# Moving five PSUM copies in a two-layer attention kernel, and another way through its first stage

### What does this kernel compute?

```python
def _L0_xattn_ref(query, key, value, mask, wq, bq, wk, bk, wv, bv, wo, bo):   # 16 heads of 16
    def proj(x, w, b):
        y = jnp.einsum('bsh,oh->bso', x, w) + b
        return y.reshape(B, -1, N_HEADS, KEY_SIZE).transpose(0, 2, 1, 3)
    q, k, v = proj(query, wq, bq), proj(key, wk, bk), proj(value, wv, bv)
    scores = jnp.einsum('bhqd,bhkd->bhqk', q, k) / np.sqrt(KEY_SIZE)
    scores = jnp.where(mask[:, None, :, :], scores, -1000000000.0)
    x = jnp.einsum('bhqk,bhkd->bhqd', jax.nn.softmax(scores, axis=-1), v)
    return jnp.einsum('bsh,oh->bso', x.transpose(0, 2, 1, 3).reshape(B, -1, H), wo) + bo
...
def _L1_xattn_ref(queries, keys, values, attn_bias, Wq, Wk, Wv, Wp):          # 16 heads of 64
    scores = jnp.einsum('bhqd,bhkd->bhqk', q, k) * D_MODEL ** (-0.5) + attn_bias
    out = jnp.einsum('bhqk,bhkd->bhqd', jax.nn.softmax(scores, axis=-1), v)
    return out.transpose(0, 2, 1, 3).reshape(B, Sq, H * Dv) @ Wp.T
...
# x: 2 x 512 x 256, ctx: 2 x 1024 x 256
x = x + jnp.tanh(g_xattn[0]) * _L0_xattn_ref(_layernorm(x), ctx, ctx, mask, ...)
x = x + jnp.tanh(g_ffn[0]) * _L0_ffn_ref(_layernorm(x), L0_ffn_ternary_weight, ...)
x = x + jnp.tanh(g_xattn[1]) * _L1_xattn_ref(_layernorm(x), ctx, ctx, fside, ...)
x = x + jnp.tanh(g_ffn[1]) * _L1_ffn_ref(_layernorm(x), gate_w, up_w, down_w, ...)
```

### What does the change do?

Layer 1, on ScalarE: at five of the sixteen heads (t = 3, 5, 7, 9 and 13) the copy of a block of values out of the score bank stands ahead of the exponential of head t + 2, where it stood behind it.

The first stage. Before, TensorE wrote the queries of 16 heads, with each pair's 32 features repeated four times down the partitions, by 128 matmuls with 32 columns of weights, upon a bias written by one matmul with the identity for each half. After, one bias matmul (ones by a diagonal tile of the bias) and two matmuls with the tokens as weights give all 256 query features of the 128 tokens; ScalarE copies each half with four repetitions into SBUF, and TensorE turns it by four transposes. Both halves stand ahead of the first key features, where the second half stood behind them. The weights of the queries are loaded ahead of those of the keys. The second half of the second key features goes to the second score bank and is made ahead of the first scores, and VectorE takes its low part ahead of all maxima, where it took both low parts between the maxima. The high part of the value weights goes from GpSimd to ScalarE, and GpSimd makes the low parts of the late context earlier and the mask's bias later.

```diff
...
         ctx_lo = sb("ctx_lo", [P, DC, SK], F32R)
         with ExitStack() as here:
-            sb("before_ctxT", [P, 2, SK], stack=here)
+            ones = sb("ones", [2 * DIM0, P], stack=here)
+            q0_bias = sb("q0_bias", [2 * DIM0, PAIRS, 2 * DIM0], stack=here)
+            sb("before_ctxT", [P, 2 * SK - 3 * P], stack=here)
             ctx = sb("ctxT", [P, DC, SK], stack=here)
         probs = sb("probs", [P, NB, SK])
...
         with ExitStack() as here:
+            q0_four = sb("q0_four", [P, PAIRS, 4, 2 * DIM0], stack=here)
             wk0_hi = sb("wk0_hi", [P, DC, P], F32R, here)
             wv0_hi = sb("wv0_hi", [P, DC, D], F32R, here)
             wq0_sb = sb("wq0", [P, DC, D], stack=here)
...
             return st.enter_context(nc.semaphore(name))
         G = {n: sem("s_" + n) for n in (
-            "warm", "clock", "wk0part", "wv0hi", "wv0lo", "maskbias", "zeroed", "identbf", "tanh", "var", "sd", "xn", "xnT", "dve",
+            "warm", "clock", "ones", "q0bias", "q0tokens", "q0four", "wk0part", "wv0hi", "wv0lo", "maskbias", "zeroed", "identbf", "tanh", "var", "sd", "xn", "xnT", "dve",
...
         def keys_bank0(c, half):
-            return ps_s[:, 0, half * 512:(half + 1) * 512] if c == 0 else (ps_o, ps_j)[half][:, :]
+            if c == 0:
+                return ps_s[:, 0, half * 512:(half + 1) * 512]
+            return ps_s[:, 1, 0:512] if half else ps_o[:, :]
+
+        def keys_made0(c, half):
+
+            return 2 * c + half + 1
         def copier(L, t, half):
...
                 sp.dma_start(T[name][tuple([slice(None)] * len(T[name].shape))], loads[name]).then_inc(LD[name], 16)
-            for name in ("x", "cols", "wk0", "wq0"):
+            for name in ("x", "cols", "wq0", "wk0"):
                 load(name)
             for half in range(2):
                 keys = slice(half * 512, (half + 1) * 512)
...
                 if c:
                     sp.dma_start(T["rows"][:, :], rows.partition_broadcast(P)).then_inc(LD["rows"], 16)
                     load("w_tern")
-                sp.wait_ge(G["k0hi"], 2 * c + 2)
+                sp.wait_ge(G["k0hi"], keys_made0(c, 1))
                 for i in range(P // w):
                     p = c * (P // w) + i
                     for at, src in ((0, k0_hi), (2 * w, k0_hi), (w, k0_lo)):
                         if src is k0_lo:
-                            sp.wait_ge(G["k0lo"], 2 * c + 2)
+                            sp.wait_ge(G["k0lo"], keys_made0(c, 1))
                         sp.dma_start(k0[at:at + w, p, :].bitcast(F32),
                                      src[i * w:(i + 1) * w, c, :].bitcast(F32)).then_inc(K0S[p], 16)
             load("wo0")
...
         def _(pool):
             pool.memset(clock[:, :], 1.0).then_inc(G["clock"], 1)
             pool.memset(warm[:, :], 1.0).then_inc(G["warm"], 1)
+            pool.memset(ones[:, :], 1.0).then_inc(G["ones"], 1)
             pool.memset(v0[:, :, :, :], 0.0).then_inc(G["zeroed"], 1)
             pool.wait_ge(LD["ident"], 16)
             pool.tensor_scalar(ident_bf[:, :], T["ident"][:, :], 1.0, 0.0, ALU.mult, ALU.add
...
             for i in (2, 3):
                 raw, hi, _ = part_tiles(i)
                 pool.tensor_scalar(hi, raw, 1.0, 0.0, ALU.mult, ALU.add).then_inc(G["parthi1"], 1)
-            pool.wait_ge(LD["wv0"], 16)
-            pool.tensor_scalar(wv0_hi[:, :, :], wv0_sb[:, :, :], 1.0, 0.0, ALU.mult, ALU.add).then_inc(G["wv0hi"], 1)
+            split(2)
             pool.wait_ge(G["wv0hi"], 1)
             pool.tensor_tensor(wv0_lo[:, :, :], wv0_sb[:, :, :], wv0_hi[:, :, :].bitcast(F32), ALU.subtract
                                ).then_inc(G["wv0lo"], 1)
+            split(3)
             pool.wait_ge(LD["mask"], 16)
             pool.tensor_scalar(mask_bias[:, :], mask_u8[:, :], -MASKED, MASKED, ALU.mult, ALU.add
                                ).then_inc(G["maskbias"], 1)
-            split(2)
-            split(3)
             pool.wait_ge(G["q0lo"], 4)
...
         def _(pe):
             def second_keys0(half):
-                keys, bank, name = slice(half * 512, (half + 1) * 512), keys_bank0(1, half), "oj"[half]
-                free(name)
-                former[name] = G["k0lo"], 3 + half
+                keys, bank = slice(half * 512, (half + 1) * 512), keys_bank0(1, half)
+                if half == 0:
+                    former["o"] = G["k0lo"], keys_made0(1, 0)
                 terms = [(w[:, c, :], k[:, c, keys]) for w, k in (
                     (wk0_hi, ctx_hi), (wk0_lo[:, :, P:D], ctx_hi), (wk0_hi, ctx_lo)) for c in range(DC)]
                 pe.wait_ge(G["parthi1" if half else "parthi"], 2)
...
                 if t >= 2:
                     pe.wait_ge(s["max"], t - 1)
                 else:
-                    pe.wait_ge(G["k0lo"], 2)
+                    pe.wait_ge(G["k0lo"], keys_made0(t, 1))
                 pe.wait_ge(K0S[p], 48)
                 pe.wait_ge(G["q0lo"], 1 + h + 2 * (p // 4))
                 for half in range(2):
...
                                    stop=(c == DC - 1))
                 mm.then_inc(G["k0"], 1)
-            def bias_queries0(half):
-
-                bias = bq_sb[:, 4 * half:4 * half + 4].unsqueeze(2).to_broadcast([P, 4, P])
-                pe.matmul(ps_t[:, half, :].rearrange("p (n q) -> p n q", q=P), T["ident"][:, :], bias,
-                          start=True, stop=False, skip_group_check=True)
-
-            def project_queries0(half):
-
-                w = 2 * DIM0
-                for i in range(4):
-                    for c in range(DC):
-                        at = (4 * half + i) * w
-                        for r in range(P // w):
-                            mm = pe.matmul(ps_t[r * w:(r + 1) * w, half, i * P:(i + 1) * P],
-                                           wq0_sb[:, c, at:at + w], xnT[:, c, :],
-                                           start=False, stop=(c == DC - 1), skip_group_check=True)
-                mm.then_inc(G["q0"], 1)
+            def turn_queries0(half):
+                pe.wait_ge(G["q0four"], half + 1)
+                of = q0_four[:, 4 * half:4 * half + 4, :, :].rearrange("p n r d -> p (n r d)")
+                turn(ps_t[:, half, :], columns(of), T["ident"][:, :]).then_inc(G["q0"], 1)
             def raise_clock(n, bank=ps_t[:, 1, 0:P]):
...
             pe.wait_ge(LD["ident"], 16)
             pe.wait_ge(G["xn"], 1)
             turn(ps_o, columns(xn), T["ident"][:, :]).then_inc(G["turn_x"], 1)
-            pe.wait_ge(LD["cols"], 16)
-            for half in range(2):
-                bias_queries0(half)
-            raise_clock(CLOCK[4], ps_j[:, 0:P])
+            pe.wait_ge(G["ones"], 1)
+            pe.wait_ge(G["q0bias"], 1)
+            pe.matmul(ps_j[:, 0:D], ones[:, :], q0_bias[:, :, :].rearrange("p n d -> p (n d)"), start=True, stop=False)
+            raise_clock(CLOCK[4])
             pe.wait_ge(LD["wq0"], 16)
             pe.wait_ge(G["xnT"], 1)
-            project_queries0(0)
+            for c in range(DC):
+                mm = pe.matmul(ps_j[:, 0:D], xnT[:, c, :], wq0_sb[:, c, :], start=False, stop=(c == DC - 1))
+            mm.then_inc(G["q0tokens"], 1)
+            for half in range(2):
+                turn_queries0(half)
             pe.wait_ge(LD["wk0"], 16)
             first_keys0(0)
             first_keys0(1)
-            project_queries0(1)
             pe.wait_ge(G["wk0part"], 2)
             second_keys0(0)
             fill(L0, ("V", 0, 0))
+            second_keys0(1)
             def project_out0(g):
                 pe.wait_ge(S["l0"]["attn"], g + 1)
...
                                  stop=(g == L0.groups - 1))
             def meanwhile0(t):
-                if t == 0:
-                    second_keys0(1)
                 if t == 1:
                     fill(L0, ("V", 0, 1))
             attention0(meanwhile0)
...
                 act.activation(warm[:, tables[0]:tables[0] + 1], warm[:, 0:1], function)
             def high_keys0(c, half):
-                act.wait_ge(G["k0"], 2 * c + half + 1)
+                act.wait_ge(G["k0"], keys_made0(c, half))
                 keys = slice(half * 512, (half + 1) * 512)
                 act.activation(k0_hi[:, c, keys], keys_bank0(c, half), ACT.Identity, bias=bk_sb[:, c:c + 1]
                                ).then_inc(G["k0hi"], 1)
...
                 raw, hi, _ = part_tiles(i)
                 act.wait_ge(LD[context_of(PARTS[i][2])], 16)
                 act.activation(hi, raw, ACT.Copy).then_inc(G["parthi"], 1)
+
+            def copy_queries0(half):
+                act.wait_ge(G["q0tokens"], 1)
+                pairs = ps_j[:, half * P:(half + 1) * P].rearrange("p (n d) -> p n d", n=4)
+                act.activation(q0_four[:, 4 * half:4 * half + 4, :, :],
+                               pairs.unsqueeze(2).to_broadcast([P, 4, 4, 2 * DIM0]), ACT.Copy).then_inc(G["q0four"], 1)
             act.wait_ge(G["warm"], 1)
             load_table(ACT.Sqrt)
...
```

(31 more changed lines are left out.)

### What did one profiled run look like?

The page is one execution under the profiler, slowest core; times in us unless marked ns, Lnnn a source line. Parts: engine busy times, 40 slices in busy tenths (PEclk is TensorE's granted clock), DMA queues, the critical chain, the costliest instruction groups (busy, mean ns, idle before and its releaser), DMA issues.

```text
span 187.9 us, 4482 instructions; the slowest of 8 cores (186.1 to 187.9 us)
## 1 busy us (share of the span) xinstructions
PE 176.5 (94%) x1786; PEld 147.5 (78%) x1786; DVE 140.6 (75%) x321; ACT 118.2 (63%) x208; POOL 57.7 (31%) x68
## 2 busy tenths in 40 slices
PE   7989999999989999999999999999999998988793
PEld 7657789777767789888897888978889897785682
DVE  2336798988897897883849888575848997595992
ACT  4254589998965146379456586575855786486430
POOL 8029200008435910000002635528133383300000
PEclk9999999999999999999999999999999999999999
DMA  2953869999369500000000000000004100000000
GB/s 60 196 210 79 201 178 232 235 330 303 131 195 246 232 3 0 0 3 0 2 0 3 0 0 5 0 0 3 2 0 157 70 2 3 0 3 0 0 3 28
DMA packets 4452, 14.65 MB, mean 78 GB/s; under 512 B 848, under 2 KB 1360, under 8 KB 3536
## 3 DMA queue, kind: packets, MB, share of 16 engines
q1 hardware_dynamic: 4288, 14.30, 26.7%
q10 hardware_dynamic: 144, 0.07, 0.1%
HBM read 11.09 MB, written 0.13 MB: 60 GB/s over the span
## 4 chain that ended last, share of the span: by engine, by line
PE 65%; DVE 20%; issue 5%; DMA 5%; ACT 3%; SPq 1%; DVEq 0%; ACTq 0%
PE ps_t L557 10%; PE ps_o L669 9%; PE ps_j L540 7%; PE ps_s L618 6%; DMA t_ctxT<-ctxT_dram 5%; DVE t_probs L1154 3%; PE ps_s L600 3%; PE ps_s L551 3%; PE ps_t L551 3%; PE ps_s L540 3%; PE ps_s L725 2%; PE ps_t L835 2%; PE ps_o L540 2%; PE ps_o L529 2%; PE ps_j L529 2%
## 5 line engine op out<-in xcount | busy, mean ns | idle before, releaser
L918 ACT ACTIVATE t_probs<-t_probs,t_negmax 128x1024 f32<-128x1024 f32 x32 | 36.8, 1150 | 17.9 <-DVE t_negmax L1154 17.8
L930 ACT ACTIVATE t_pt<-ps_t 128x512 f32<-128x512 f32 x49 | 27.4, 599 | 5.2 <-PE ps_t L557 5.0
L557 PE MATMUL ps_t<-t_ident,t_probs 128*128 128x128 f32 x224 | 30.0, 274 | 0.4 <-DVE t_pt L1174 0.4
L557 PEld LDWEIGHTS ps_t<-t_ident,t_probs 128*128 128x128 f32 x224 | 25.6, 140 | 4.6 <-issue 1.0
L456 POOL TENSOR_SCALAR t_rec_wide<-t_rec 128x128 f32<-128x128 f32 x12 | 4.7, 388 | 58.6 <-DVE t_rec L1161 26.6
L669 PE MATMUL ps_o<-t_pt,t_v 128*64 128x128 f32 (+1 forms) x416 | 21.5, 277 | 1.0 <-ACT t_v L1025 0.6
L1154 DVE CUSTOM_DVE_ANT_0 t_probs<-ps_s,t_mask_bias 128x1024 f32<-128x1024 f32 x16 | 19.4, 1219 | 3.3 <-PE ps_s L600 3.2
L669 PEld LDWEIGHTS ps_o<-t_pt,t_v 128*64 128x64 f32 (+1 forms) x416 | 16.7, 124 | 5.6 <-issue 4.2
L1154 DVE CUSTOM_DVE_ANT_0 t_probs<-ps_s,t_fside 128x1024 f32<-128x1024 f32 x16 | 19.4, 1216 | 2.0 <-PE ps_s L618 2.0
L483 POOL TENSOR_TENSOR t_w_fp<-t_w_fp,t_wblk 128x512 bf16<-128x512 bf16 x12 | 12.7, 1059 | 25.6 <-DVE t_w_fp L1396 25.6
L750 PE MATMUL ps_t<-t_clock 128*128 128x128 bf16 x218 | 14.9, 236 | 2.8 <-POOL t_clock L407 1.0
(11 more groups left out here) (270 smaller groups left out, 435.5 us busy)
## 6 DMA issues: line engine op xcount, KB each, us to landing
t_w_raw<-w_ff_dram SPq DMA_DIRECT2D x3, 1024.0 KB, 12.3
t_k<-t_k_hi SPq DMA_DIRECT2D x16, 128.0 KB, 3.5
t_ctxT<-ctxT_dram SPq DMA_DIRECT2D x2, 512.0 KB, 9.0
t_k<-t_k_lo SPq DMA_DIRECT2D x8, 128.0 KB, 3.9
t_wk<-wk_dram SPq DMA_DIRECT2D x1, 1024.0 KB, 8.6
t_wq<-wq_dram SPq DMA_DIRECT2D x1, 1024.0 KB, 8.4
t_wv<-wv_dram SPq DMA_DIRECT2D x1, 1024.0 KB, 12.2
t_wp<-wp_dram SPq DMA_DIRECT2D x1, 1024.0 KB, 5.6
```

Source lines behind the costliest of these rows:

```text
L557: mm = pe.transpose(bank[:, i * P:(i + 1) * P], piece, eye)
L918: act.activation(probs[:, t % NB, :], probs[:, t % NB, :], ACT.Exp, scale=-1.0, bias=negmax[:, n, t:t + 1], accum_out=den[:, n, t:t + 1]). ...
L930: act.activation(pt[:, g % 2, t % L.side, chunks, :].rearrange("p c q -> p (c q)"), turn_bank(L, t, half)[0], ACT.Copy).then_inc(s["copyac ...
```

### How long did it take before?

| what | value |
|---|---|
| time, median of 3 (lowest to highest) | 189.78 us (189.75 to 189.80) |
| profiled execution | 189.72 us |
| its span, slowest core (core 6) | 187.9 us |
| spans of the eight cores | 186.1 to 187.9 us |
| granted TensorE clock, all cores | 0.998 to 1.000 |
| TensorE busy | 176.5 us, 94% of the span |
| VectorE busy | 140.6 us, 75% |
| ScalarE busy | 118.2 us, 63% |
| GpSimd busy | 57.7 us, 31% |
| chain that ended last | TensorE 65%, VectorE 20%, issue 5%, DMA 5%, ScalarE 3% |

### What was predicted before the run?

The prediction took TensorE to bound the slowest core's chain through the front and most of layer 1. Gains of 0.8 (front), 1.3 and 0.5 us (layer 1) make 2.6, less 0.3: 187.5 us, range 186.5 to 188.6.

### What happened to the run time?

New time over old: 0.9905, so faster.

The changed kernel takes 187.89 us where the kernel before took 189.70 us beside it: ratio 0.9905, 95% interval 0.9885 to 0.9924, so 1.8 us faster. The prediction was 187.5 us (186.5 to 188.6). Ratios leave out the slow executions (two of the changed kernel's nineteen, 205.5 and 206.5 us), in which several cores show a lower mean granted clock.

A forecast was written before the change was run, and what follows sets the result against it.

The forecast's parts named there:

- 1.8 us for layer 1: Layer 1: value copies moved ahead of exponentials end TensorE's waits, 1.3 us before the scores plus about 0.5 us.
- 0.3 us for which no row was given: Whole kernel: 0.3 us taken off the summed gain of 2.6 us for what other waits take back.
- four copies take away 1.3 us of TensorE's idle time: Layer 1, ahead of the scores: TensorE's four waits of 0.3 to 0.4 us go, 1.3 us together.
- the fifth copy takes away 0.5 us of a 0.6 us wait: Layer 1, copy at 155.35 us: moved forward, it stops holding the weighing of values for 0.6 us; about 0.5 us.
- the exponentials start as before: Layer 1, ScalarE: exponentials behind the moved copies start no later, since their maxima come later than the values.
- the front gives 0.8 us: Front: query matmuls move ahead of the context's landing, low parts leave the maxima; first transposes 0.7 to 0.9 us earlier.
- the clock as the strongest way to a slower kernel: Front: TensorE idles before the context lands, clock halves, matmuls take 3 to 4 us more, about 190.8 us; slower 0.07.

### Why was the prediction right on the time and wrong on the front?

**The cause of the gain is layer 1.** The time fell by 1.8 us (ratio 0.9905, 0.9885 to 0.9924). With nothing but the five value copies in front of their exponentials the kernel took 187.79 us, ratio 0.9889 (0.9862 to 0.9916): that alone is as much as the whole change brought. From the first scores of layer 1 to the last instruction of VectorE every core takes 108.3 to 108.4 us before and 106.0 to 106.1 us after, 2.3 us less. The way there is the one forecast: copying values out of the score bank ahead of an exponential that waits for its maximum frees the bank sooner, and TensorE's next scores start at once.

**The time came out in the range partly by luck.** The sum was 1.8 us for layer 1 and 0.8 us for the front, less 0.3 us for which no row was given, 2.3 us in all. Layer 1 gave 0.5 us more than its term and the front about nothing. The two errors cancel most of each other.

**Step: four copies take away 1.3 us of TensorE's idle time.** Right in kind, a little small: 1.6 us. The values had been ready for two microseconds and were copied behind an exponential that itself waited for its maximum; ScalarE had been idle for 0.9 to 1.5 us in front of that exponential, and the copy of 0.6 us fits in. The idle times of 0.3 to 0.4 us, for which the profile named no releaser ("issue"), went in full. The term was mis-sized because the twelve matmuls of the scores took 1.65 to 1.67 us behind these waits and take 1.59 without them, which adds about 0.07 us each time.

**Step: the fifth copy takes away 0.5 us of a 0.6 us wait.** Right in kind, small again: with this copy alone moved the stage is 0.7 us shorter, on every core.

**Step: the exponentials start as before.** Right: on the slowest core the first and the last of the five still wait 0.18 and 0.33 us for their maximum, and one between them starts 0.04 us behind its own.

**Step: the front gives 0.8 us, the first transposes of layer 0 coming 0.7 to 0.9 us earlier.** This is the step that failed. From the start of the first key features to these transposes the kernel before takes 13.61 to 13.66 us, the changed one 12.7 us on one core and 13.5 to 14.3 us on the other seven. The forecast took the query matmuls (1.89 us) off the chain and looked at VectorE's order, but not at who delivers the next operand. Where nothing holds TensorE up it reaches the first values 1.9 us earlier, 5.1 us behind the first key features in place of 7.0, and there it needs the low part of the value weights from GpSimd. The change puts a subtraction of 1.3 to 1.7 us on the late context in front of just that. In the profile of the changed kernel TensorE waits for it on four of the five cores that kept their clock, by 0.2, 0.5, 0.9 and 1.4 us. With this one order on GpSimd swapped, the kernel took 186.73 us, ratio 0.9827 (0.9793 to 0.9862), and the transposes came 12.4 to 12.8 us behind the first key features on all cores: the 0.8 us of the forecast, and a little more. So an operand that comes late is a cause of the missing gain, shown by the swap. It is not the only one: the swap also ended the meeting of two engines told next, and no core lost clock in its profile.

**The front's second loss is a meeting of two engines.** In the changed kernel GpSimd's subtraction can run while VectorE makes the low parts of the early context. On one core VectorE's two then took 2.54 us in place of 1.29, GpSimd's 1.72 in place of 1.3, and on two cores TensorE waited 0.6 and 1.4 us for VectorE's low part. With GpSimd held back until VectorE was done, VectorE's two took 1.29 us on three cores (1.8 to 2.2 us on the others, beside GpSimd's instructions on the high parts), and TensorE still waited 1.6 us on these three for the value weights, which came even later. The ratio was 0.9944 (0.9920 to 0.9969), no better than the changed kernel's. How the loss divides between the order and the meeting stays open.

**Step: the clock as the strongest way to a slower kernel.** The forecast named it as the rival: TensorE idles ahead of the context's landing, and the granted clock falls to half. It happened on three of eight cores, the slowest among them, at a smaller price than the 3 to 4 us forecast. On the slowest core TensorE is now busy 1.23 of the 2 us from 8 to 10 and 1.04 of the next 2. (Core 6 of the same execution was busy 1.31 and 0.97 us of these and kept 1.00, so these figures do not tell the cores apart.) Windows of the slowest core (from:to, length, busy time of PE, PEld, DVE, ACT and POOL with counts, granted clock, DMA share, GB/s):

```profile
8.00:10.00 2.00, 1.23 (x9) 0.84 (x8) 0.00 (x0) 1.55 (x3) 0.00 (x0) 1.00 0.88 174
10.00:12.00 2.00, 1.04 (x2) 0.64 (x3) 1.16 (x2) 1.95 (x4) 0.00 (x0) 0.86 1.00 383
12.00:14.00 2.00, 2.00 (x3) 0.68 (x2) 1.97 (x3) 0.00 (x0) 1.74 (x3) 0.50 0.10 34
14.00:16.00 2.00, 2.00 (x6) 0.91 (x4) 1.19 (x2) 1.21 (x2) 1.99 (x2) 0.79 0.00 0
```

At 0.50, the 1.2 GHz level, the first key features took 5.37 us in place of 3.67, a loss of 1.7 us. Its first transposes come 14.10 us behind the first key features, 0.45 us later than before (13.64 us), without any wait for the value weights: on this core, which set the time, the clock ate the front's gain. The Trainium skill says the same of the two levels ("TensorE: Matmul & The Clock Gate", "What's actually happening": half rate after idling, full rate when busy), and the trace agrees on the two levels, 1.00 and 0.50. Filling the idle time with matmuls on constants kept the clock at 1.00 on all cores and gained nothing: 188.22 us, ratio 0.9908 (0.9883 to 0.9933), while the first key features started 0.5 us later in the mean of the cores, behind the added matmuls. How much the time would fall with the clock kept for free stays open.

**What did not add up.** With the front alone changed the kernel took 189.26 us, ratio 0.9974 (0.9952 to 0.9995), so the two parts by themselves make 0.9889 x 0.9974 = 0.9863, and the whole change measured 0.9905, in executions apart from these. By these ratios the front's own worth lies between a gain of about 0.5 us (front alone) and a loss of about 0.3 us (0.9905 against 0.9889). Both are short of the 0.8 us forecast. The gain of the front alone has a likely source outside the forecast. In eleven of sixteen executions of the kernel before beside it two cores ran at a lower mean clock (0.983 to 0.985), median 190.06 us; the five others have a median of 189.21 us, and the front-alone kernel, which never had such a pair, took 189.26. The spans of the single cores say the same. Over all cores whose mean clock stayed above 0.99, in executions on one chip, the mean span is 186.7 us for the kernel before, 186.7 with the front alone changed, 184.6 with the layer-1 copies alone, and 183.7 with both changes and GpSimd's order swapped. So the front as it was built is worth nothing there, and with the swap 0.9 us, close to the 0.8 of the forecast.

### What carries over to other kernels?

A copy that frees a bank for the busiest engine belongs in front of a longer instruction that is going to wait anyway; look in the trace for the idle time ahead of that long instruction, and if it is longer than the copy, the move is free. When work is taken off a chain, follow the chain on to its next operand on every engine that feeds it and ask when each is delivered: the gain is that of the latest one. Here the order of two instructions on GpSimd, and what met it, decided over about 0.9 us: a front worth nothing or one worth what was forecast. And work removed ahead of a wait for DMA can cost the clock of what stands behind that wait.

### What did the runs show of the hardware?

In these traces instructions of VectorE and GpSimd on SBUF hold each other up, and the smaller one can lose several times its own length. Near the end of layer 0, core 1 of the changed kernel, where VectorE adds a bias to a 128x128 tile while GpSimd subtracts two tiles:

```profile
51.59 1.30 DVE L1202 TENSOR_SCALAR t_attn<-t_attn,t_cols 128x128 f32<-128x128 f32 x1
...
51.55 1.26 POOL L438 TENSOR_TENSOR t_wv_lo<-t_wv,t_wv_hi 128x512 fp32r<-128x512 f32 x1
```

and core 0 of the kernel before, where it starts just ahead of GpSimd:

```profile
49.92 0.29 DVE L1191 TENSOR_SCALAR t_attn<-t_attn,t_cols 128x128 f32<-128x128 f32 x1
...
50.01 1.33 POOL L428 TENSOR_TENSOR t_wv_lo<-t_wv,t_wv_hi 128x512 fp32r<-128x512 f32 x1
```

VectorE's instruction of 0.29 us takes 1.30 when it starts 0.04 us within GpSimd's, and ends just behind it (52.89 and 52.81 us). The front of core 0 reads the same way, as if the two took turns: VectorE's second subtraction, 0.69 us elsewhere, took 1.77 and ended at 14.70 us, 0.54 behind GpSimd's end at 14.16; and GpSimd's next, started at 14.12 and 1.28 us elsewhere, took 1.73 and ended 1.14 behind VectorE's. No run isolated this. The Trainium skill names the sharing ("GPSIMD Engine Reference", "8. Key points": the two share SBUF interfaces, with contention for VectorE instructions with two SBUF inputs or in a two-port mode); the trace agrees for the subtractions, which have two SBUF inputs, while the mode of the bias's instruction is seen in no trace.

What such meetings cost differs by core and execution, as GpSimd's work here starts when a DMA lands (it had waited 2.21 us for the value weights of layer 1 on core 1). The stretch from the sixth maximum of layer 0 to layer 1's first scores takes 45.8 to 46.4 us on the cores of the kernel before and 45.9 to 47.2 us on those of the changed kernel. On its cores 2 and 4, where the bias's instruction took 0.29 us each time, the stretch is 46.07 and 45.92 us, on cores 1 and 3, where it once took 1.30 and 1.40 us, 47.24 and 47.14 us. Before, the slowest core took 46.41 us. Of the 1.28 us by which the stages ahead of layer 1 are longer on the slowest core, this is 0.83, and the fallen clock 0.45.

The granted clock also has a step of 0.81. With the layer-1 change alone it stood on two of the four cores of a die for some 15 us, and their sixth maximum came 1.6 us later. The Trainium skill tells of such a limit at 13/16 for a whole die ("TensorE: Matmul & The Clock Gate", "Seeing it yourself"); the size agrees with 0.81, but here two cores had it and the other two of their die did not.
